# A two-layer transformer kernel: second layer's attention and experts in two halves of 256 tokens

**Trace summary.** One profiled execution on the slowest core, in us unless ns is written; L12 is line 12 of the kernel. 1 busy time (PEld: TensorE's weight loads), 2 busy tenths in 40 slices (PEclk: granted clock), 3 DMA queues, 4 the chain that ended last, 5 costly groups with the idle time before them and its releaser, 6 DMA issues.

```text
span 308.5 us, 7221 instructions; the slowest of 8 cores (300.9 to 308.5 us)
## 1 busy us (share of the span) xinstructions
PE 275.7 (89%) x2893; PEld 194.8 (63%) x2893; DVE 204.1 (66%) x477; ACT 173.2 (56%) x323; POOL 162.4 (53%) x148
## 2 busy tenths in 40 slices
PE   8799987999999877889999987999799999999980
PEld 3245654757445355656776765776647889999970
DVE  3846376426666857899999999565265965555555
ACT  1465944344223266899788787556106476666640
POOL 2444079960000069999878872576220565555651
PEclk9988888888668876888888898999999999999996
DMA  6999641017000000001102100255000000000001
GB/s 143 246 160 195 199 139 69 2 25 114 0 2 0 0 3 1 2 0 70 55 18 68 39 35 2 82 156 176 0 2 0 4 3 0 2 2 3 0 2 34
DMA packets 7473, 15.84 MB, mean 51 GB/s; under 512 B 2032, under 2 KB 4240, under 8 KB 7184
## 3 DMA queue, kind: packets, MB, share of 16 engines
q1 hardware_dynamic: 6576, 11.08, 12.4%
q0 software_dynamic: 432, 3.93, 7.6%
q10 hardware_dynamic: 432, 0.37, 0.4%
HBM read 19.05 MB, written 0.26 MB: 63 GB/s over the span
## 4 chain that ended last, share of the span: by engine, by line
PE 57%; DVE 20%; ACT 9%; issue 7%; POOL 4%; DMA 1%; POOLq 0%; DVEq 0%; ACTq 0%
PE ps L721 51%; DVE mxw L1497 4%; DVE region L1505 3%; ACT ps L651 2%; DVE bst L1228 1%; PE ps L1017 1%; DMA x<-in_x 1%; POOL region L471 1%; ACT region L650 1%; POOL rstd L352 1%; DVE gu_b L1473 1%; DVE region L1455 1%; DVE mxb L1306 1%; PE ps L873 1%; PE ps L1108 1%
## 5 line engine op out<-in xcount | busy, mean ns | idle before, releaser
L721 PE MATMUL ps<-masks_b,ident_b 128*128 128x128 bf16 (+2 forms) x295 | 62.7, 329 | 3.9 <-DVE mxb L1306 1.7
L721 PE MATMUL ps<-region 128*128 128x256 bf16 (+7 forms) x428 | 59.3, 312 | 5.2 <-DVE mxw L1497 3.9
L471 POOL TENSOR_TENSOR region<-stage,region 128x512 bf16<-128x512 f32 x32 | 37.0, 1162 | 32.0 <-ACT region L706 31.9
L721 PEld LDWEIGHTS ps<-masks_b,ident_b 128*128 128x128 bf16 x295 | 25.3, 105 | 34.3 <-issue 21.8
L721 PE MATMUL ps<-xh,gu_b 128*128 128x256 bf16 x384 | 46.6, 273 | 0.0
L1598 DVE TENSOR_TENSOR stage<-region,ps 128x256 f32<-128x256 f32 x64 | 26.2, 419 | 24.9 <-ACT region L712 24.8
L721 PEld LDWEIGHTS ps<-region 64*128 64x128 bf16 (+3 forms) x428 | 27.5, 104 | 23.4 <-issue 8.7
L721 PEld LDWEIGHTS ps<-xh,gu_b 128*128 128x128 bf16 x384 | 36.4, 98 | 3.7
L712 ACT ACTIVATE region<-ps 128x256 f32<-128x256 f32 x64 | 23.8, 384 | 18.0 <-PE ps L721 17.9
L1306 DVE TENSOR_REDUCE mxb<-ps 128x2 bf16<-128x512 f32 (+1 forms) x28 | 18.2, 686 | 19.9 <-PE ps L721 19.9
L1497 DVE TENSOR_REDUCE mxw<-ps 128x2 bf16<-128x1024 f32 (+3 forms) x32 | 25.6, 824 | 5.8 <-PE ps L721 5.5
(11 more groups left out here) (201 smaller groups left out, 478.9 us busy)
## 6 DMA issues: line engine op xcount, KB each, us to landing
gu_b<-in_gu POOLq DMA_DIRECT2D x1, 2048.0 KB, 23.3
first_w<-in_gu SPq DMA_DIRECT2D x4, 512.0 KB, 3.6
stage<-in_gu SPq DMA_DIRECT2D x4, 512.0 KB, 3.9
stage<-in_wqkv SPq DMA_DIRECT2D x2, 512.0 KB, 14.2
first_w<-in_down SPq DMA_DIRECT2D x2, 512.0 KB, 4.2
stage<-in_down SPq DMA_DIRECT2D x2, 512.0 KB, 3.3
down_b<-in_down POOLq DMA_DIRECT2D x1, 1024.0 KB, 11.6
wqkv_b<-in_wqkv POOLq DMA_DIRECT2D x1, 768.0 KB, 10.8
```

The source lines that it names most:

```text
L471: pool.tensor_tensor(h1[:, n % 4, 1, :], h1f[:, n % 4, :], h1[:, n % 4, 0, :], ALU.subtract)\
L721: return pe.matmul(o, l, r, start=start, stop=stop, skip_group_check=True)
```

**Old kernel.**

| what | before |
|---|---|
| median of 3 runs | 303.38 us |
| lowest and highest run | 303.27 and 305.74 us |
| span of the profiled execution, slowest of 8 cores (core 6) | 308.5 us |
| spans of the 8 cores | 300.9 to 308.5 us |
| median span of cores 0 to 3, and of cores 4 to 7 | 303.9 and 306.5 us |
| TensorE matmul busy | 275.7 us (89%) |
| VectorE busy | 204.1 us (66%) |
| ScalarE busy | 173.2 us (56%) |
| GpSimd busy | 162.4 us (53%) |

**Reference program.**

```python
B, S, D = 8, 512, 128
x = x + layernorm(L0_attn(layernorm(x)))      # layer 0: not touched
x = x + layernorm(L0_ffn(layernorm(x)))       # not touched
x = x + layernorm(L1_attn(layernorm(x)))
x = x + layernorm(L1_ffn(layernorm(x)))

def L1_attn(x):                               # 16 heads of 64, causal
    q, k, v = split(x @ wqkv.T)
    q, k = rope(rmsnorm(q)), rope(rmsnorm(k))
    return softmax(causal(q @ k.T * 64 ** -0.5)) @ v  @ wo.T

def L1_ffn(x):                                # 8 experts, the best 2 of each token
    probs = softmax(x @ gate_w.T)
    combine = top2(probs) / sum(top2(probs))
    gate, up = split(x @ gate_up_w[e].T)      # 512 each, every expert for every token
    return sum_e(combine[e] * ((up * gelu(gate)) @ down_w[e].T))
```

**Modification.** Attention now runs in 8 rounds: rounds 0 to 3 take four heads each for the first 256 tokens, rounds 4 to 7 the same heads for the second 256 tokens, with keys of all 512. The output projection of the first half, its two norms, its transposition and its logits stand among the last rounds; those of the second half stand among the expert steps of the first half. The experts run all 8 for the first half and then all 8 for the second. The ring of PSUM banks for `up` has 4 banks where it had 6. The inverse roots of the first half are taken on ScalarE (Ln, Exp), those of the second on GpSimd, whose power also replaces the second half's exponent of the router. The filler matmuls ahead of the experts are gone, and a step of the experts waits only for its own expert's weights.

```diff
-PARTS1 = ((0,), (1, 3), (2,))
-PIECES1 = ((0, 1024), (1024, 2048), (2048, 2560))
-ROW_UNITS = (((3, 0),), ((2, 0), (0, 384)), ((1, 0),))
+HT = T // 2
+HS = S // 2
+QUADS = PAIRS // 2
+ROUNDS = 2 * QUADS
+OFF, DIAG = 0, 1
+WIDTH1 = (512, 384)
+PIECES1 = (((0, DIAG), (1, DIAG)), ((0, OFF), (0, DIAG), (1, OFF), (1, DIAG)))
+ROW_UNITS = ((((1, 0), (0, 256)),), (((3, 0),), ((2, 0),)))
-OUT_AT = {(6, 0): (0,), (6, 1): (1,), (6, 2): (2,), (6, 3): (3,), (6, 4): (4,), (7, 2): (5,), (9, 4): (6, 7)}
+OUT_AT = {(6, 0): (0,), (6, 1): (1,), (6, 2): (2,), (6, 3): (3,), (7, 0): (-1,), (7, 1): (4,)}
-RING = 6
+RING = 4
-ROUTER = (4, 5, 6, 8)
+ROUTER = {0: (0, 0), 1: (0, 1), 2: (0, 2), 3: (0, 3), 17: (1, 0), 18: (1, 1), 19: (1, 2), 21: (1, 3)}
+B_AT = {"turn": 0, "out": 1, "stats": 4, "update": 6, "normalise": 8, "rows": 9, "copy": 9, "low": 11, "logits": 12, "top": 14}
+A_END_AT = (40, 41, 43)
...
-                    for t in range(T):
-                        tile = slice(t * P, (t + 1) * P)
-                        last = mm(ps[:, tile_bank(p, kind), tile], xh[:, kx, tile], wqkv_b[:, kw, q],
+                    for t in range(HT):
+                        tile = slice((HT * c + t) * P, (HT * c + t + 1) * P)
+                        last = mm(ps[:, tile_bank(r, kind), 256 * t:256 * t + 256], xh[:, kx, tile], wqkv_b[:, kw, q],
...
-            output(PAIRS - 1).then_inc(y_ps, 1)
-            keep_clock_up(32, 5, ident_b, masks_b[:, 0:512])
-            pe.wait_ge(split, CHUNKS)
-            for t in range(T):
-                pe.wait_ge(em_ready, t + 1)
-                last = pe.transpose(ps[:, 7, t * P:(t + 1) * P], em[:, t, :], ident_f)
-            last.then_inc(xmT_ps, 1)
-            keep_clock_up(5, 5, ident_b, masks_b[:, 0:512])
...
+                if s == ROUNDS - 1:
+                    output(QUADS)
+                    turn_chunks(QUADS + 1)
+                if s == ROUNDS:
+                    turn_em(0)
+                    output(QUADS + 1)
+                    turn_chunks(QUADS + 2)
+                    logits(0)
+                    output(QUADS + 2)
 
             def up(k):
-                n, half = divmod(k, 2)
+                c, n = divmod(k, NE * FC)
                 e, f = divmod(n, FC)
                 if k >= RING:
                     pe.wait_ge(h1_ready, k - RING + 1)
-                q = slice(256 * half, 256 * half + 256)
+                if n == 0:
+                    pe.wait_ge(xh_lo, c + 1)
+                if c == 0 and f == 0:
+                    pe.wait_ge(split, QKV_CHUNKS + DOWN_CHUNKS + e + 1)
+                q = slice(HS * c, HS * c + HS)
...
             for k in range(HALVES + LAG + 1):
...
+                if k == B_AT["turn"]:
+                    turn_chunks(2 * QUADS - 1)
+                if k == B_AT["out"]:
+                    output(2 * QUADS - 1)
+                if k == B_AT["rows"]:
+                    turn_em(1)
+                if k == B_AT["logits"]:
+                    logits(1)
...
+                    if r == ROUNDS - 1:
+                        dve.wait_ge(y_ps, 3)
+                        stats(0, y_rows).then_inc(var_ready, 1)
...
+                        if r == ROUNDS - 1:
+                            dve.wait_ge(root_act, 5)
+                            add_rows(0)
+                            stats(0, x_rows(0)).then_inc(var_ready, 1)
...
             for k in range(HALVES):
                 product(k)
+                if k == B_AT["stats"]:
+                    dve.wait_ge(y_ps, 4)
+                    stats_for_pool(1, y_rows)
+                if k == B_AT["update"]:
+                    dve.wait_ge(root_pool, 2)
+                    add_rows(1)
+                    stats_for_pool(1, x_rows(1))
+                if k == B_AT["normalise"]:
+                    dve.wait_ge(root_pool, 3)
+                    normalise_rows(1)
...
+                if k == A_END_AT[0]:
+                    dve.wait_ge(dn_read, NE)
+                    stats_for_pool(0, em_rows(0))
```

More of the change, by code:

```diff
@@ L451, in _ @@
             chunk = QKV_CHUNKS
-            for s in range(-FILL, PAIRS - 2):
-                rest, new = pair_at(s, 2), pair_at(s, 3)
+            for s in range(-FILL, ROUNDS - 2):
+                rest, new = round_at(s, 2), round_at(s, 3)
                 for _ in range(SPLIT_AT.get(s, 0)):
@@ L464, in _ @@
                 split_chunk(k)
[L466 to L471, removed]
+            for m in range(NE * FC):
+                if m in B_ROOT_AT:
+                    inverse_root(B_ROOT_AT[m], half(1))
+                if m == B_EXP_AT:
+                    pool.wait_ge(lg_max, 2)
+                    pool.tensor_tensor(pr[:, half(1), :], natural[:, half(1), :], pr[:, half(1), :], ALU.pow).then_inc(lg_exp, 1)
+                if m == A_ROOT_AT:
+                    inverse_root(9, half(0))
+                pool.wait_ge(h1_hi, m + 1)
+                pool.tensor_tensor(h1[:, m % 4, 1, :], h1f[:, m % 4, :], h1[:, m % 4, 0, :], ALU.subtract)\
                     .then_inc(h1_lo, 1)
-            inverse_root(7)
+            inverse_root(10, half(1))
         @block.scalar
@@ L657, in take_chunk @@
                 act.copy(aoT[k % 3], bank(6)).then_inc(aoT_ready, 1)
[L659 to L691, removed]
@@ new lines, in take_rows @@
+            def take_rows(c):
+                act.wait_ge(xmT_ps, c + 1)
+                if c:
+                    act.wait_ge(lg_ps, c)
+                act.copy(xmT, ps[:, 6, 0:HS])
+                act.copy(xh[:, 0, HS * c:HS * c + HS], ps[:, 6, 0:HS]).then_inc(xh_hi, 1)
+            for s in range(-FILL - 1, ROUNDS):
+                now, rows, turn, new, ahead = (round_at(s, k) for k in range(5))
+                for r in now:
+                    take_beside(r, 1)
+                    exponents(r, 1)
+                    if r == ROUNDS - 1:
+                        root_half(5)
+                for r in turn:
+                    high_part(r, 0)
+                for r in new:
+                    square_tile(r, 1)
+                    copy_tile(r, 1)
+                for r in now:
+                    if COUNT1[r] > 2:
+                        take_beside(r, 2)
+                        exponents(r, 2)
+                        if r == ROUNDS - 1:
+                            root_half(6)
+                for r in new:
+                    root_unit(r, 0)
+                for r in now:
+                    if COUNT1[r] > 2:
+                        take_beside(r, 3)
+                        exponents(r, 3)
+                for r in rows:
+                    copy_max1(r)
+                for r in new:
+                    high_values(r)
+                for r in turn:
+                    high_part(r, 1)
+                for r in new:
+                    root_unit(r, 1)
+                for r in rows:
+                    take_beside(r, 0)
+                    exponents(r, 0)
+                for r in ahead:
+                    copy_tile(r, 0)
+                    square_tile(r, 0)
@@ L1014, in turn_part @@
                     pe.wait_ge(b_lo, n)
-                for t in range(T):
-                    src = zn[p % 2][a].rearrange("p (t m) -> p t m", t=T)[:, t, :]
-                    last = pe.transpose(ps[:, 7, t * P:(t + 1) * P], src, ident_f)
+                for x in range(2):
+                    for t in range(HT):
+                        col = (HT * x + t) * P
+                        last = pe.transpose(ps[:, 7, col:col + P], zn[r % 2][a][:, 256 * t + P * x:256 * t + P * x + P],
+                                            ident_f)
                 last.then_inc(b_tr, 1)
@@ L1068, in rows1 @@
+                for qb, col in ROW_UNITS[c][unit]:
                     w = (qb + 1) * P
@@ L1071, in rows1, with turn_max1 @@
                 last.then_inc(sr1, 1)
-            def turn_max1(p):
-                pe.wait_ge(mx1_done, NU1 * (p + 1))
+            def turn_max1(r):
+                pe.wait_ge(mx1_done, FIRST1[r + 1])
                 dst = ps[:, 4, 0:S // 2].bitcast(BF16)
-                for t in range(T):
-                    last = pe.transpose(dst[:, t * P:(t + 1) * P], mxw[:, p % 2, t, :], ident_b)
+                for n in range(T):
+                    last = pe.transpose(dst[:, n * P:(n + 1) * P], mxw[:, r % 2, n, :], ident_b)
@@ L1087, in values1 @@
                 else:
[L1088 to L1098 removed]
+                    pe.wait_ge(nm_ready, min(r + 3, ROUNDS))
@@ L1114, in output @@
                     pe.wait_ge(loaded["late"], all_of["late"])
-                    pe.wait_ge(b_lo, 2 * PAIRS)
-                for t in range(T):
-                    last = mm(ps[:, 7, t * P:(t + 1) * P], aoT[k % 3][:, t * P:(t + 1) * P],
-                              c["wo1"][:, k * P:(k + 1) * P], start=k == 0 and t == 0, stop=k == PAIRS - 1)
-                return last
-            def chunk_beside(s, part):
-                for k in OUT_AT.get((s, part), ()):
-                    if k:
-                        output(k - 1).then_inc(out_ps, 1)
```

(194 more changed lines are left out.)

509 lines of the change are left out of this document (240 added, 269 removed).

**After the run.** The edit cost 1.6% of the run time.

The changed kernel is slower: its runs stand to those of before as 1.0156 to 1, 95% interval 1.012 to 1.0192, which on 303.69 us is 4.7 us. (Runs in which some cores were held at a lower clock are left out of the ratio; the plain medians are 310.17 and 303.69 us.) 292 us was forecast.

A forecast was written before the change was run, and what follows sets the result against it. Attention rounds were taken as paced by TensorE and VectorE together, the expert stage as bound by TensorE alone, with a serial stretch between. The terms gave 303.4 - 12 - 1 - 1.5 + 2 + 1.5 = 292.4; forecast 292 us, range 284 to 299.

The forecast's parts named there:

- The serial stretch between attention and experts goes: Between last values and first expert matmuls: the 14.8 us gap goes, some 3 us of its work moves, about 12 us gained.
- The tail works on two tiles and gives 1.5 us: From 295.7 us to the end, 12.8 us: it works on two tiles where it had four, 1.5 us gained.
- The router's VectorE pieces give 1 us: Expert stage: the router's VectorE pieces between the products no longer stand ahead of a full ring, 1 us gained.
- The second half's norms, in a ring of 4, stall the experts for about 1.5 us: Expert stage: the second half's norms, with a ring of 4 instead of 6, stall the experts, about 1.5 us lost.
- Light and heavy rounds lose 2 us: Attention: four light rounds held by the chain, four heavy ones by TensorE with the output projection, 2 us lost.
- TensorE and VectorE together pace the rounds: Attention rounds: both engines bound them, busy 38.1 and 38.6 of 40 us from 140 to 180 us.
- The way named for a slower kernel, light rounds that keep 11.6 us beside heavy ones of 15: Attention: light rounds near 11.6 us, heavy ones 15, adding 14 us and more, ending at 306; slower by over 1%: 0.04.

**Why the prediction was wrong.**

It forecast 292 us by a sum of five terms; the kernel became 1.56% slower, 4.7 us on 303.69. The main cause: the two terms of cost, 2 us for uneven attention rounds and 1.5 us for a stall among the experts, measured 11.8 and about 7 us, while the gap that was to go did go. On a core with the same granted clock in both kernels the account is +0.4 (start), +11.8 (attention), -15.9 (serial stretch), +10.0 (experts), -2.6 (tail), together +3.7 us.

- **The serial stretch between attention and experts goes: right.** It was put at 14.8 us; from the last values matmul to the first expert matmul it went from 15.9 to 0.0 us. The forecast then put 3 us of the gap's work inside the expert stage and nothing of it, beside the output projection, into the last attention rounds; it cost 4.6 us there and about 3.3 among the experts.
- **The tail works on two tiles and gives 1.5 us: right in kind**, and 2.6 us in size.
- **The router's VectorE pieces give 1 us: not seen.** The gate and up matmuls had not waited at all for a free bank before; in the changed kernel they waited 1.8 us, and with the steps spread still 0.9.
- **The second half's norms, in a ring of 4, stall the experts for about 1.5 us: the step that decided the sign.** With 3 us of moved work, 1.5 of stall and 1 us gained at the router, the expert stage should have grown by 3.5 us; it grew by 10.0. The norm is a chain VectorE, GpSimd, VectorE, GpSimd, VectorE, TensorE, whose steps were put at expert steps 4, 6, 8 and 9. Each step of the experts takes about 1 us of TensorE (12 matmuls of 82.5 ns). VectorE had more to do in these steps than they left it: from 229.2 to 240.5 us it was busy with the router, the products and the norms, and waited only 0.34 us for GpSimd's roots; some small operations of the norms were longer there beside GpSimd's (0.86 us for 0.15, and 1.48 for 0.60). So it reached the products late, TensorE ran out of free banks for 1.1 us, and in step 9 it stood 3.4 us waiting for the normalised rows. With the same steps at 6, 10, 14 and 18, and the router at 29 to 33, the stage took 65.1 instead of 71.8 us, and the kernel, at a ratio of 0.9911 (0.9878 to 0.9944), was faster than the one before. The rows were ready even later then (241.0 us for 239.7), but TensorE came for them at 243.3 us instead of 236.1 and didn't wait. The forecast priced the stall by the size of the operations and not by the place where TensorE asks for their result. With the steps spread, the ring of 4 and the moved work together cost the remaining 3.3 us. A ring of 6 under the packed steps was not run; the 3.4 us are no wait for a bank.
- **The clock.** After TensorE had been nearly idle, for 0.28 busy of the 2 us ahead of 239 us, its granted clock read 0.55 and 0.59 in the next two stretches of 2 us, near the 1.2 GHz level; with the steps spread it stayed at 1.00. The Trainium skill, TensorE: Matmul & The Clock Gate, Part 1: The HAM clock gate, names such a drop after idling; the trace agrees. The fall is part of the 6.7 us, by the matmuls' busy time about 2 of them, and wasn't in the forecast. A second one comes at the first heavy round: in the traced execution of the changed kernel five of the eight cores read 0.50 to 0.62 there for at least 4 us, and one interval took 14.4 to 15.7 us on them where it took 13.0 to 13.1 on the other three. So the 11.8 us are the least that attention lost; over the eight cores it took 120.5 us in the median, for 107.2 on core 0 of the kernel before.
- **Light and heavy rounds lose 2 us: wrong by a factor of six.** The idea was that light rounds give back what heavy ones cost. Light rounds took 7.5, 8.7 and 10.2 us where full ones had taken 9.0, 10.1 and 11.2: they carry a whole round's projection and rotation, and GpSimd was busy for 7.7 to 7.8 of 8 us. They gave 3.8 us back, and another 1.8 at the start. But projection runs three rounds ahead of the scores, so the last two projections still stood beside the first heavy rows and columns: those intervals took 14.1 and 13.1 us where the rounds of before took 11.2. The two last intervals took 12.0 and 16.5 for 10.6 and 14.1. Behind them, with values of 84 instead of 60 matmuls a round, the way to the last values matmul took 20.7 us for 11.9. With the first half's norms and logits taken out of the last rounds, attention still took 114.4 us against 107.2: 4.6 us of the loss are the inlined work, and 7.2 us stay with the shape of the rounds. Which part of the shape costs what was not tested apart.
- **TensorE and VectorE together pace the rounds: misread.** That reading came from a core whose clock was granted at 0.81. On a core of the same execution at clock 1.00, TensorE was busy for 7.0 to 7.6 of 8 us and VectorE for 7.9 to 8.0, with GpSimd between 6.3 and 7.8. VectorE was the fullest engine. Whether TensorE's spare time was a reserve for heavier rounds, no run shows.
- **GpSimd as the account of the rounds' loss: tested and fallen.** Without GpSimd's four weight splits (subtractions that make the low parts, 2.13 us each) beside the rounds, the changed kernel stayed at 1.0183 (1.0156 to 1.021), and the kernel before at 0.9998 (0.9969 to 1.0027). On a core whose clock read 1.00 in both traces two intervals shortened by 1.1 and 0.5 us.
- **The way named for a slower kernel, light rounds that keep 11.6 us beside heavy ones of 15: right in direction, for another reason.** The light rounds took 7.5 to 10.2 us; the heavy ones, at 12 to 16.5 us, and the experts' stall made the loss.

What stays open: how the 6.7 us divide between the spreading of the norms and that of the router, which engine holds the first heavy round (TensorE waited 1.98 us for VectorE's last maximum there), how much of the 7.2 us an earlier end of the projections would save, and why the clock falls on some cores at that boundary.

**What to carry to other kernels.**

When a dependent chain across engines is laid beside a stage bound by one engine, count in steps of that stage how long the chain takes with everything else that its engines do in these steps, and let the bound engine ask for the result only behind that. Here the rows were ready at 239.7 us packed and at 241.0 us spread; moving its links from 2 to 4 steps apart, and TensorE's request from step 9 to step 18, was worth 2.4% and turned a loss into a gain. And splitting a pipeline into light and heavy rounds keeps the sum of the work but not the overlap: ask which engine holds the light rounds, and what still stands beside the heavy ones in the drain.

**What the runs showed of the hardware.**

Tiny VectorE operations got several times longer beside a GpSimd operation. On core 0 of the changed kernel a product of two numbers per partition lasted until GpSimd's subtraction ended (235.24 + 1.16 = 236.40 us, 235.56 + 0.86 = 236.42 us). VectorE's timeline:

```profile
235.56 0.86 DVE L1668 TENSOR_TENSOR means<-mv,rstd 128x2 f32<-128x2 f32 x1
```

And GpSimd's:

```profile
235.24 1.16 POOL L500 TENSOR_TENSOR region<-stage,region 128x512 bf16<-128x512 f32 x1 [0.24 <-ACT region L758]
```

With the steps spread, both runs of that line took 149 to 150 ns; there a neighbouring operation on 128x2 numbers, started at 234.07 us, took 0.86 us for 0.17, beside a subtraction from 233.74 to 234.90 us. Two normalising operations on 128x128 took 1.48 us together in the changed kernel, beside a subtraction from 238.47 to 239.62 us, and 0.60 us with the steps spread. The Trainium skill, SBUF — State Buffer, SBUF: two separate sides, calls the port pair that VectorE and GpSimd share an exclusive lock, held for a whole instruction, when the VectorE one has two SBUF inputs; the two rows agree. The router's last product of 128x16 ran beside a GpSimd subtraction too, at 232.0 us, and took 0.88 us.

A power on GpSimd costs much for little: 2.90 us for 128x16 elements on core 0, and 0.69 to 0.73 us for 128x2; ScalarE's exponent of 128x32 took 0.23 us in the chain of the kernel before.
